# Fewer GpSimd operations per far column, another order of VectorE's stencil work, and an earlier first list

### Which function is being tuned?

```python
def conv(x):                                   # x: (4, 32, 32, 128), group-normed input of the first block
    xp = x @ in_w + in_b
    x1 = silu(batchnorm(depthwise3x3(x, dw_k)))
    offset = x1 @ off_w + off_b                # (N, H, W, 8 groups, 9 points, 2)
    mask = softmax((x1 @ mask_w + mask_b).reshape(N, H, W, G, 9), -1)
    loc = ref + grid + offset / norm           # where each point samples xp, padded by 1
    samples = bilinear_sample(pad(xp), 2 * loc - 1)   # 4 corners per point, 16 channels per group
    return (samples * mask).sum(points) @ out_w + out_b

x = x + conv(groupnorm(x))
t = tokens(x)                                  # (4, 1024, 128)
t = t + attention(layernorm(t), W)             # softmax over 1024 keys
t = t + moe_ffn(layernorm(t))                  # 8 experts, top 2 per image, gelu, layer norm behind
```

### What was edited?

GpSimd: the copies `got_at` and `got_mid` go to one tile; the cell's index is computed by one operation per column, directly ahead of its gathers, from a corner sum made earlier; taps of both kinds are handled for all 4 slots in one operation instead of two. For one column that is 28 operations beside the gathers in place of 33, for two 36 in place of 40, for three 44 in place of 47. VectorE: the product that stood between the addition of point 4 and the outer product of point 5 goes behind the last addition; the list of chunk 0 is made inside the first stencil ahead of the addition of point 4, and not behind the first products. TensorE: the fix of the samples is added at tap 24 in place of 21, the projection starts at tap 27 in place of 25. ScalarE: in the first preparation the exponential of the mask comes ahead of hat 2 in place of hat 4.

```diff
@@ -63,7 +63,7 @@
 UNITS = len(UNIT_AT)
 
 BEGIN = 2
-AT_CONV, AT_FAR, AT_SAMPLES, AT_PROJECT, AT_OFFSETS = 4, 18, 21, 25, 32
+AT_CONV, AT_FAR, AT_SAMPLES, AT_PROJECT, AT_OFFSETS = 4, 18, 24, 27, 32
 
 
 AT_LIST = 4
@@ -73,7 +73,7 @@
 
 
 POINT_FILL = (1, 2, 2, 2, 2, 2, 2, 2, 2)
-STENCIL_FILL = (0, 0, 0, 0, 1, 0, 0, 0, 1)
+STENCIL_FILL = (0, 0, 0, 0, 0, 0, 0, 0, 2)
 
 EXP_AT = 4
 
@@ -582,7 +580,7 @@
 
             silu(0)
 
-            def prepare(k):
+            def prepare(k, exp_at=EXP_AT):
 
                 sc.wait_ge(off_mm, k + 2)
                 if not isinstance(k, int) or k > 0:
@@ -596,7 +594,7 @@
                 sc.wait_ge(off_done, k + 1)
                 sc.sem_inc(act_waited, 1)
                 for t in range(TAPS):
-                    if t == EXP_AT:
+                    if t == exp_at:
                         sc.wait_ge(logits_done, k + 1)
                         sc.sem_inc(act_waited, 1)
                         mf = mask[:, :, :].rearrange("p g q -> p (g q)")
@@ -649,7 +647,7 @@
                 sc.activation(far_counts[:, bass.ds(k % 2, 1), :].rearrange("a s o -> a (s o)"),
                               pair[1][0:1, 0:FAR_COLS], ACT.Copy).then_inc(far_done, 1)
 
-            prepare(0)
+            prepare(0, 2)
             signs_of(0)
             silu(1)
             count_out(0)
@@ -1201,9 +1199,9 @@
             wait(pads_out, 16 * N_PADS)
             gp.memset(stencil[:, 1, :], 0.0).then_inc(stencil_clear, 1)
             own(gp.memset(fix[:, :, :, :], 0.0))
-            for v in (got_off, got_at):
-                own(gp.memset(v[:, :, :], 0.0))
-            own(gp.memset(got_mid[:, :, :], 0.0))
+            own(gp.memset(got_off[:, :, :], 0.0))
+            own(gp.memset(got_here[:, :, :, :], 0.0))
+            own(gp.memset(low[:, :, :], 0.0))
             own(gp.memset(tap_c[:, :, :, :, :], 0.0))
             own.wait()
             own.alone = None
@@ -1221,27 +1219,27 @@
                 here = place[:, :, :].rearrange("p r (a o) -> p (r a) o", o=GP)
                 now, middle = bass.ds(col, 1), bass.ds(group % G * PTS + PTS // 2, 1)
                 step(gp.tensor_copy(got_off[:, j, :], xy[:, bass.ds(row3, 3), now].rearrange("p a o -> p (a o)")), 1, False)
-                step(gp.tensor_copy(got_at[:, j, :], here[:, bass.ds(row3, 3), now].rearrange("p a o -> p (a o)")), 2, False)
-                step(gp.tensor_copy(got_mid[:, j, :], here[:, bass.ds(row3, 2), middle].rearrange("p a o -> p (a o)")),
+                step(gp.tensor_copy(got_here[:, j, 0, :], here[:, bass.ds(row3, 3), now].rearrange("p a o -> p (a o)")), 2, False)
+                step(gp.tensor_copy(got_here[:, j, 1, 0:2], here[:, bass.ds(row3, 2), middle].rearrange("p a o -> p (a o)")),
                      3, True)
                 gp.sem_clear(point)
 
             def cells(n):
 
-                at, per = got_at[:, 0:n, 0:2], [P, n, 4]
-                step(gp.tensor_tensor(pos[:, 0:n, :], got_off[:, 0:n, 0:2], at, ALU.add), 1, True)
-                step(gp.tensor_scalar(pos[:, 0:n, :], pos[:, 0:n, :], H + 0.5, -2.5, ALU.min, ALU.max), 2, True)
-                step(gp.tensor_scalar(low[:, 0:n, :], pos[:, 0:n, :], NEAREST, NEAREST, ALU.add, ALU.subtract), 3, True)
+                at, per = got_here[:, 0:n, 0, 0:2], [P, n, 4]
+                step(gp.tensor_tensor(pos[:, 0:n, :], got_off[:, 0:n, 0:2], at, ALU.add), 1, False)
+                step(gp.tensor_tensor(cell_f[:, 0:n, :], corner[:, :].unsqueeze(1).to_broadcast(per),
+                                      got_here[:, 0:n, 0, 2:3].to_broadcast(per), ALU.add), 2, True)
+                step(gp.tensor_scalar(pos[:, 0:n, :], pos[:, 0:n, :], H + 0.5, -2.5, ALU.min, ALU.max), 3, True)
+                step(gp.tensor_scalar(low[:, 0:n, :], pos[:, 0:n, :], NEAREST, NEAREST, ALU.add, ALU.subtract), 4, True)
                 step(gp.tensor_tensor(cell_at[:, 0:n, :], low[:, 0:n, :], stride[:, :].unsqueeze(1).to_broadcast([P, n, 2]),
-                                      ALU.mult), 4, True)
-                step(gp.tensor_tensor(cell_c[:, 0:n], cell_at[:, 0:n, 0], cell_at[:, 0:n, 1], ALU.add), 5, True)
-                step(gp.tensor_tensor(cell_c[:, 0:n], cell_c[:, 0:n], got_at[:, 0:n, 2], ALU.add), 6, True)
-                step(gp.tensor_tensor(cell_f[:, 0:n, :], corner[:, :].unsqueeze(1).to_broadcast(per),
-                                      cell_c[:, 0:n].unsqueeze(2).to_broadcast(per), ALU.add), 7, True)
-                step(gp.tensor_copy(cell_now[:, 0:n, :], cell_f[:, 0:n, :]), 8, True)
+                                      ALU.mult), 5, True)
                 gp.sem_clear(point)
 
             def gather(j):
+                step(gp.tensor_scalar(cell_now[:, j, :], cell_f[:, j, :], cell_at[:, j, 0:1], cell_at[:, j, 1:2], ALU.add, ALU.add),
+                     1, True)
+                gp.sem_clear(point)
                 for a in range(4):
                     gp.indirect_dma_start(
                         out=got[:, j, a, :], out_offset=None, in_=table,
@@ -1250,33 +1248,33 @@
 
             def corner_weights(n):
 
-                near = [P, n, 2, 2]
-                step(gp.tensor_tensor(cell_at[:, 0:n, :], pos[:, 0:n, :], low[:, 0:n, :], ALU.subtract), 1, False)
-                step(gp.tensor_tensor(tap_d[:, 0, 0:n, :], low[:, 0:n, :], got_at[:, 0:n, 0:2], ALU.subtract), 2, False)
-                step(gp.tensor_tensor(tap_d[:, 1, 0:n, :], low[:, 0:n, :], got_mid[:, 0:n, :], ALU.subtract), 3, True)
+                near, all_near = [P, n, 2, 2], [P, 2 * BATCH, 2, 2]
+                step(gp.tensor_tensor(tap_d[:, :, :, :], low[:, :, :].unsqueeze(1).to_broadcast([P, 2, BATCH, 2]),
+                                      got_here[:, :, :, 0:2].rearrange("p j i x -> p i j x"), ALU.subtract), 1, False)
+                step(gp.tensor_tensor(cell_at[:, 0:n, :], pos[:, 0:n, :], low[:, 0:n, :], ALU.subtract), 2, True)
+                step(gp.tensor_tensor(tap_c[:, :, :, :, :].rearrange("p k j c x -> p (k j) c x"),
+                                      side[:, :, :].unsqueeze(1).to_broadcast(all_near),
+                                      tap_d[:, :, :, :].rearrange("p k j x -> p (k j) x").unsqueeze(2).to_broadcast(all_near),
+                                      ALU.add), 3, False)
                 step(gp.tensor_scalar(frac[:, 0:n, 0, :], cell_at[:, 0:n, :], -1.0, 0.5, ALU.mult, ALU.add), 4, False)
-                step(gp.tensor_scalar(frac[:, 0:n, 1, :], cell_at[:, 0:n, :], 0.5, 1.0, ALU.add, ALU.mult), 5, False)
-                for i in range(2):
-                    step(gp.tensor_tensor(tap_c[:, i, 0:n, :, :], side[:, :, :].unsqueeze(1).to_broadcast(near),
-                                          tap_d[:, i, 0:n, :].unsqueeze(2).to_broadcast(near), ALU.add), 6 + i, i == 1)
+                step(gp.tensor_scalar(frac[:, 0:n, 1, :], cell_at[:, 0:n, :], 0.5, 1.0, ALU.add, ALU.mult), 5, True)
                 flat = tap_c[:, :, :, :, :].rearrange("p k j c x -> p (k j c x)")
-                step(gp.tensor_tensor(flat, flat, flat, ALU.mult), 8, True)
+                step(gp.tensor_tensor(flat, flat, flat, ALU.mult), 6, False)
                 step(gp.tensor_tensor(w_now[:, 0:n, :, :], frac[:, 0:n, :, 0:1].to_broadcast(near),
-                                      frac[:, 0:n, :, 1].unsqueeze(2).to_broadcast(near), ALU.mult), 9, False)
-                step(gp.tensor_scalar(tap_c[:, 0, 0:n, :, :], tap_c[:, 0, 0:n, :, :], float(REACH * REACH) + 0.5, None, ALU.is_le),
-                     10, False)
-                step(gp.tensor_scalar(tap_c[:, 1, 0:n, :, :], tap_c[:, 1, 0:n, :, :], float(PAD * PAD) - 0.5, None, ALU.is_ge),
-                     11, True)
-                for i in range(2):
-                    step(gp.tensor_tensor(reach[:, i, 0:n, :, :], tap_c[:, i, 0:n, :, 0:1].to_broadcast(near),
-                                          tap_c[:, i, 0:n, :, 1].unsqueeze(2).to_broadcast(near), ALU.mult), 12 + i, i == 1)
+                                      frac[:, 0:n, :, 1].unsqueeze(2).to_broadcast(near), ALU.mult), 7, True)
+                step(gp.tensor_scalar(tap_c[:, 0, :, :, :], tap_c[:, 0, :, :, :], float(REACH * REACH) + 0.5, None, ALU.is_le), 8, False)
+                step(gp.tensor_scalar(tap_c[:, 1, :, :, :], tap_c[:, 1, :, :, :], float(PAD * PAD) - 0.5, None, ALU.is_ge), 9, False)
                 w_flat = w_now[:, 0:n, :, :].rearrange("p j a b -> p j (a b)")
-                step(gp.tensor_tensor(w_flat, w_flat, got_off[:, 0:n, 2:3].to_broadcast([P, n, 4]), ALU.mult), 14, False)
+                step(gp.tensor_tensor(w_flat, w_flat, got_off[:, 0:n, 2:3].to_broadcast([P, n, 4]), ALU.mult), 10, True)
+                both = tap_c[:, :, :, :, :].rearrange("p k j c x -> p (k j) c x")
+                step(gp.tensor_tensor(reach[:, :, :, :, :].rearrange("p k j a b -> p (k j) a b"),
+                                      both[:, :, :, 0:1].to_broadcast(all_near),
```

(16 more changed lines are left out.)

### Where does the old version spend its time?

How to read it: one execution, slowest core, us unless ns; L and a number is a source line. 1 busy time by engine, 2 the same in 40 slices (tenths; PEclk the granted TensorE clock), 3 DMA queues, 4 the chain that set the end, 5 groups by cost and what they waited for, 6 DMA issues and landing times. The chain is left out here.

```text
span 705.7 us, 11135 instructions
## 1 busy us (share of the span) xinstructions
PE 587.9 (83%) x3518; PEld 438.2 (62%) x3518; DVE 563.8 (80%) x1028; ACT 233.9 (33%) x343; POOL 371.2 (53%) x432
## 2 busy tenths in 40 slices
PE   6979878789288568757977769889999999989995
PEld 4547556567176356455656558757777777776674
DVE  4669999999489869949999999927777766654877
ACT  6155307125006104303505100133544444424431
POOL 6504697688768858956985897201212211123312
PEclk9899999989789889969999798999999999999998
DMA  7097203003003003300000000000000000004111
GB/s 186 31 350 237 78 2 106 0 2 110 0 1 108 1 1 128 137 0 1 3 1 0 4 1 1 0 1 1 1 1 0 1 1 1 1 1 105 50 41 45
DMA packets 26238, 30.71 MB, mean 44 GB/s; under 512 B 5572, under 2 KB 18324, under 8 KB 26196
## 3 DMA queue, kind: packets, MB, share of 16 engines
q1 hardware_dynamic: 24094, 29.77, 12.8%
q0 software_dynamic: 1408, 0.36, 0.6%
q10 hardware_dynamic: 694, 0.01, 0.1%
HBM read 25.07 MB, written 5.05 MB: 43 GB/s over the span
## 5 line engine op out<-in xcount | busy, mean ns | idle before, releaser
L892 PE MATMUL banks<-ident,prod 128*128 128x128 f32 x1440 | 218.8, 297 | 54.4 <-DVE prod L1591 52.3
L892 PEld LDWEIGHTS banks<-ident,prod 128*128 128x128 f32 x1440 | 177.7, 152 | 112.3 <-DVE prod L1591 85.8
L1591 DVE TENSOR_TENSOR prod<-shifted,stencil 128x1024 f32 (+3 forms) x208 | 216.0, 1076 | 0.1
L1351 POOL TENSOR_TENSOR rstd_now<-mv_now,neg_half 128x2 f32<-128x2 f32 x32 | 22.9, 716 | 107.8 <-DVE mv_now L1643 107.8
L1246 POOL DMA_INDIRECT got<-padded,cell_now x44 | 70.4, 1601 | 17.1 <-issue 11.6
L836 PE MATMUL pair<-xg,dw_diag 128*128 128x512 f32 x144 | 73.0, 607 | 0.1
L1011 PEld LDWEIGHTS banks<-shifted 128*128 128x128 f32 x512 | 60.2, 192 | 8.1 <-issue 6.1
L1011 PE MATMUL banks<-shifted 128*128 128x128 f32 x512 | 63.3, 277 | 2.3 <-ACT shifted L716 1.4
L991 PE MATMUL pair<-shifted 128*128 128x512 f32 x128 | 61.1, 599 | 0.6 <-ACT shifted L699 0.6
L1658 DVE TENSOR_REDUCE neg_max<-pair 128x1 f32<-128x1024 f32 x32 | 39.2, 1224 | 23.6 <-PE pair L991 22.5
L1526 DVE TENSOR_TENSOR outer<-hats 128x800 f32<-128x800 f32 x56 | 55.7, 994 | 1.2
(11 more groups left out here) (253 smaller groups left out, 950.1 us busy)
## 6 DMA issues: line engine op xcount, KB each, us to landing
shifted<-padded SPq DMA_DIRECT2D x42, 256.0 KB
shifted<-padded SPq DMA_DIRECT2D x14, 640.0 KB
res<-in_x_dram SPq DMA_DIRECT2D x4, 512.0 KB, 6.2
padded<-stage SPq DMA_DIRECT2D x4, 512.0 KB, 7.8
stage<-in_L_ffn_W_dram SPq DMA_DIRECT2D x16, 128.0 KB, 2.2
out_dram<-res SPq DMA_DIRECT2D x16, 128.0 KB, 1.8
got<-padded,cell_now POOLq DMA_INDIRECT x44, 3.2
padded<-stencil SPq DMA_DIRECT2D x2, 228.0 KB, 2.6
```

What stands on the lines that cost most here:

```text
L892: mm = pe.matmul(acc_of(c, r), prod[:, slot, r * G:(r + 1) * G, :].rearrange("p g c -> p (g c)"), ident[:, :], is_transpose=True, start=(t ...
L1591: ins = ve.tensor_tensor(prod[:, dx:dx + n, :, :], shifted[:, dx:dx + n, bass.ds(((c % HALF) * ROWS + dy) * G, ROWS * G), :], stencil_of[: ...
```

### What were the times without the change?

| | us |
|---|---|
| median of 3 runs | 709.69 |
| the profiled execution | 707.59 |
| its span | 705.7 |
| busy TensorE / VectorE / ScalarE / GpSimd | 587.9 / 563.8 / 233.9 / 371.2 |
| VectorE busy from 310 to 450 us | 138.62 of 140 |
| VectorE busy from 195 to 251.4 us | 46.74 of 56.4 |

### What was predicted before the run?

GpSimd sets the pace where the change acts, and VectorE waits for it. The waits shrink by 12.0 + 2 x 3.9 = 19.8 us, of which 19 were kept: 691 us, range 684 to 702 us.

### Did it help?

The edit saved 2.5% of the run time.

The changed kernel takes 690.86 us (median of 4 runs, 689.96 to 692.03), beside 708.54 us for the kernel before (median of 4 runs, 707.2 to 710.75): a ratio of 0.9748, 95% interval 0.9716 to 0.9781. The profiled execution has a span of 688.9 us in place of 705.7.

The account below looks back on a forecast made before the run.

Parts of the forecast that it names:

- Only the 30.1 us that VectorE waits for GpSimd are to be had: VectorE idles ahead of three far lists for 12.0, 9.0 and 9.0 us; at most 30.1 us can be gained.
- The first list earlier, 9.6 us: Chunk 0: the list made inside the first stencil removes nearly all of the 9.6 us GpSimd idled for it.
- Fewer operations, some 3 us per chunk: GpSimd, two columns: 36 small operations for 40, at 1.06 us each beside busy VectorE, less added waits: some 3 us per chunk.
- The drain one point earlier, about 5 us: A GpSimd copy of 5.39 us behind the MAX8 looks held until VectorE drains; draining one point earlier saves about 5 us.
- Less idle time on VectorE makes GpSimd slower, so 9.0 us fall by 3.9 and 12.0 vanish: GpSimd saves about 8 us per chunk, VectorE gets less: 9.0 us waits fall by 3.9 each, the 12.0 us wait vanishes.
- About a us from the earlier exponential: First preparation on ScalarE: the earlier exponential is worth about a us or nothing.
- The way to a slower kernel, later taps on TensorE that make the hats late: Samples' fix and projection delay ScalarE's hats, VectorE waits up to 3 us in six turns, drain brings nothing: 718 us.

### Why was the prediction right, and which step missed?

The forecast was 691 us, and the changed kernel took 690.86. The agreement of the times is closer than that of the gains: the forecast took 19 us off a median of 709.69 us, and beside the 708.54 us measured with the changed kernel the gain is 17.7. The main cause of the gain is that GpSimd, which paces the sampling chunks, is no longer held off for 5 to 10 us behind each far list, and that it begins on the first list earlier. VectorE's waits ahead of three lists fell from 12.0, 9.0 and 9.0 us to 0, 5.9 and 5.9, and the span by 16.8 us. Put back one at a time in the changed kernel, the product behind the addition of point 4 costs 11.4 us (702.23 us), the late first list 6.8 us (697.69 us), and GpSimd's operations of before 0.7 us, which isn't measurable (691.54 us, with a ratio of 0.9745 beside 0.9748). The parts overlap and needn't add up.

- *Only the 30.1 us that VectorE waits for GpSimd are to be had.* Right: with 18.2 us of these waits gone, the rest of VectorE's timeline stayed nearly as it was.
- *The first list earlier, 9.6 us.* The mechanism was right, the size somewhat less: GpSimd takes the list 7.6 us earlier (59.64 for 67.21), as its own memsets last until 59.03 us. The early start helps only the wait ahead of the fourth list: with the list late again in the changed kernel that wait is 7.8 us, and the two later ones stay at 5.9.
- *Fewer operations, some 3 us per chunk.* This step failed. It counted operations at 1.06 us each and subtracted only the added waits. With GpSimd's operations of before in the changed kernel the time stayed the same. The one new operation per column, an addition of two per-partition scalars with conversion to integers, has a median of 2.10 us, where three operations for all columns had 0.95, 0.94 and 0.83 us. From list to list a two-column chunk gains 0.9 us, the three-column chunk loses 1.6 us in GpSimd's time, and the kernel gains nothing that can be measured. In the three-column chunk the part up to the last gather takes 4.2 us more and the part behind it 2.6 less, so the loss lies where the new operation stands.
- *The drain one point earlier, about 5 us.* Right, and it carries the result. A drain is a wait of VectorE for the end of its own last operation. The copy that took 5.39 us behind the fourth and the fifth list ended at VectorE's next drain; that drain now comes earlier, and the copy takes 2.30 us behind the fourth list and 0.18 behind the fifth. In chunk 0 the longest hold, as GpSimd's long operations behind a list are called here, went from 9.74 to 3.93 us. With a wait for the addition alone added to the kernel before, and no product moved, the kernel took 703.11 us (ratio 0.9909, 0.9878 to 0.9941), and the later waits fell from 9.0 to 6.9. The prediction took the hold as one that lasts until VectorE drains, without saying why it begins: a wait directly behind the MAX8, alone, took the kernel before to 695.43 us (ratio 0.9793, 0.9755 to 0.9831) and left no GpSimd operation of the sampling above 2.3 us, so it begins with the MAX8.
- *Less idle time on VectorE makes GpSimd slower, so 9.0 us fall by 3.9 and 12.0 vanish.* The direction was right, the size somewhat less: they fell by 3.1 us each, and the 12.0 vanished. A wait for the addition alone, in the kernel before, gives 2.1 of the 3.1, though it shortens the copy by 5.2 us; GpSimd's new operations give 1.0.
- *About a us from the earlier exponential.* It gave 2.1 us in the profiled executions (first outer product at 45.89 for 47.96), and 1.5 us (46.51) in the run that changed only this and the taps. With it and the later taps alone the kernel took 705.84 us (ratio 0.9952, 0.9927 to 0.9976).
- *What the prediction left out.* 18.2 + 2.1 = 20.3 us, but the span fell by 16.8. Of the 3.5 us between, 2.4 lie between the second list and the seventh, where VectorE's time outside the three waits is 239.3 us in place of 236.9. That goes with the new drain: with the product put back it is 237.0 us, and with one wait for the addition added to the kernel before it is 238.7. Another 0.8 are lost behind the last product, where the first layer norm starts 17.6 us earlier and the end only 16.8. There TensorE's granted clock was 0.73 from 455 to 457 us and 0.50, the lower of its levels (1.2 GHz), from 457 to 459, behind 2 us in which it was busy for 0.27; the kernel before had 1.00 at the same work, from 466 to 478 us. That the total came out within 0.2 us is thus partly luck: the operations and the early list were put too high, the exponential too low, and these losses at nothing.
- *The way to a slower kernel, later taps on TensorE that make the hats late.* It didn't happen: with them VectorE waited for nothing new.

The Trainium skill, "SBUF — State Buffer", section "SBUF: two separate sides", says that VectorE operations with two inputs in SBUF and GpSimd operations that read SBUF take a common pair of ports as an exclusive lock for a whole instruction. The trace agrees for most of VectorE's stretches, where small GpSimd operations take about 1 us in place of 0.2, ending 0.1 to 0.2 us into a VectorE operation. Behind a MAX8 it differs: the copy of 9.19 us, at 137.77 us in the kernel before, lasted through the ten VectorE operations that followed the MAX8, and the measurement decides.

### What carries over to other kernels?

Where GpSimd runs small operations beside a busy VectorE, look in its timeline for one that takes several us where its like takes 1, and see where it ends on VectorE's: here one wait behind the MAX8 gave 14 us alone, where the whole change gave 18, with no work moved. Whether it would add to the rest of the change was not tried. Counting operations isn't a price: check what an operation that stands for several costs, and whether it is issued per item where they were issued per batch. An earlier start on a paced loop counts only until the first point at which both engines meet again; behind that only a shorter turn does.

### What did the runs show of the hardware that was not expected?

- A GpSimd operation issued behind VectorE's MAX8, which reads PSUM, mostly doesn't get in between VectorE's following operations, but only when VectorE next waits for its own result: 9.19 us (137.77 to 146.96, VectorE's addition ended at 146.91) in the kernel before, 9.21 us with the product put back. A gap of 0.04 us behind the MAX8 is enough to prevent it. One hold ended without such a wait: the conversion of the first list in the kernel before, 3.47 us from 67.21 us on, ended 0.12 us into a reduction of VectorE that had begun at 70.56, ahead of the end of the product before it. Why a MAX8 does this, what else ends it, and whether its source in PSUM matters stays open.
- A GpSimd tensor_scalar over 128x4 elements with two per-partition scalars and an integer output took 0.84 to 2.95 us, median 2.10, beside a busy VectorE. Which of these properties makes it slow stays open.
